# Gated cross-attention block: the inversion of the softmax sums at a later step, SyncE's transfers in another order, and the two rows of maxima in one transfer

### What is the reference?

```python
q = layernorm(x) @ W_Q + b_Q                # x: (4, 1024, 256), 16 heads of 16
k = ctx @ W_K + b_K; v = ctx @ W_V + b_V    # ctx: (4, 154, 256)
sim = einsum('bhqd,bhkd->bhqk', q, k) / sqrt(16)
sim = where(mask, finfo.min, sim)
attn = softmax(sim, axis=-1)
out = einsum('bhqk,bhkd->bhqd', attn, v).reshape(B, LQ, 256)
x = x + tanh(g_xattn) * (out @ W_O + b_O)
h = silu(layernorm(x) @ w_gate.T / 127) * (layernorm(x) @ w_up.T / 127)   # hidden 768
x = x + tanh(g_ffn) * (h @ w_down.T / 127)
```

### What was edited?

`invert` moves from step 2 to step 5 of a half, `residual` from step 7 to 8, and `out_project` from steps 5 and 6 to 6 and 7. `chunk_stats(3)` moves ahead of the loop. In each half SyncE now stacks queries and maxima first, then sends the attention output and fetches it split, then handles the inverses and the new queries, then the maxima, and at last the transposing transfer of an odd half, which was its first. The two rows of maxima go in one transfer instead of two.

```diff
--- before.py
+++ after.py
@@ -379,10 +379,8 @@
 
             def stack_max(n, t):
                 sp.wait_ge(max_bounced[t], 16 * (n + 1))
-                for r in range(2):
-                    row = HEAD_ROWS * r + MAX_ROW
-                    sp.dma_start(q_stack[row:row + 1, n % 2, HALF_PAIRS * t:HALF_PAIRS * (t + 1), :],
-                                 max_scratch[t].rearrange("i r a t q -> r a t i q")[r]).then_inc(max_stacked[t], 16)
+                sp.dma_start(q_stack[MAX_ROW:HEAD_ROWS + MAX_ROW + 1:HEAD_ROWS, n % 2, HALF_PAIRS * t:HALF_PAIRS * (t + 1), :],
+                             max_scratch[t].rearrange("i r a t q -> r a t i q")).then_inc(max_stacked[t], 16)
 
             def bounce_o(half):
                 sp.wait_ge(pv_sb, GROUPS * (half + 1))
@@ -453,52 +451,37 @@
             bounce_max(0, 1)
 
             for c in range(CHUNKS):
-                half = DT * c
-
-                if c == 0:
-                    stack_max(0, 1)
-                elif c + 1 < CHUNKS:
-                    stack_q(c + 1, 1)
-                if c:
-                    stack_max(c, 1)
-                if 2 <= half < DRAM_HALVES + 2:
-                    bounce_inv(half - 2)
-                if 1 <= half < DRAM_HALVES + 1:
-                    bounce_o(half - 1)
-                if c + 4 < CHUNKS:
-                    load_x(c + 4)
-                if c + 2 < CHUNKS:
-                    bounce_q(c + 2, 0)
-                if 2 <= half < DRAM_HALVES + 2:
-                    spread_inv(half - 2)
-                if 1 <= half < DRAM_HALVES + 1:
-                    split_o(half - 1)
-                if c + 1 < CHUNKS:
-                    bounce_max(c + 1, 0)
-
-                half += 1
-                if c + 3 < PREPARED:
-                    transpose_x(c + 3)
-                if c + 2 < CHUNKS:
-                    stack_q(c + 2, 0)
-                if c + 1 < CHUNKS:
-                    stack_max(c + 1, 0)
-                if 2 <= half < DRAM_HALVES + 2:
-                    bounce_inv(half - 2)
-                if half < DRAM_HALVES + 1:
-                    bounce_o(half - 1)
-                if c in (3, 4):
-                    sp.dma_start(wi_gu[:, :, c - 3, :], rows((w_gate_t, w_up_t)[c - 3])).then_inc(weights_loaded, 16)
-                if c == 5:
-                    sp.dma_start(wi_d[:], rows(w_down_t)).then_inc(weights_loaded, 16)
-                if c + 2 < CHUNKS:
-                    bounce_q(c + 2, 1)
-                if 2 <= half < DRAM_HALVES + 2:
-                    spread_inv(half - 2)
-                if half < DRAM_HALVES + 1:
-                    split_o(half - 1)
-                if c + 1 < CHUNKS:
-                    bounce_max(c + 1, 1)
+                for t in range(DT):
+                    half = DT * c + t
+
+                    if t and c + 2 < CHUNKS:
+                        stack_q(c + 2, 0)
+                    if c and not t and c + 1 < CHUNKS:
+                        stack_q(c + 1, 1)
+                    if c and not t or half == 0:
+                        stack_max(c, 1)
+                    if t and c + 1 < CHUNKS:
+                        stack_max(c + 1, 0)
+                    if 1 <= half < DRAM_HALVES + 1:
+                        bounce_o(half - 1)
+                    if not t and c + 4 < CHUNKS:
+                        load_x(c + 4)
+                    if t and c in (3, 4):
+                        sp.dma_start(wi_gu[:, :, c - 3, :], rows((w_gate_t, w_up_t)[c - 3])).then_inc(weights_loaded, 16)
+                    if t and c == 5:
+                        sp.dma_start(wi_d[:], rows(w_down_t)).then_inc(weights_loaded, 16)
+                    if 1 <= half < DRAM_HALVES + 1:
+                        split_o(half - 1)
+                    if 2 <= half < DRAM_HALVES + 2:
+                        bounce_inv(half - 2)
+                    if c + 2 < CHUNKS:
+                        bounce_q(c + 2, t)
+                    if 2 <= half < DRAM_HALVES + 2:
+                        spread_inv(half - 2)
+                    if c + 1 < CHUNKS:
+                        bounce_max(c + 1, t)
+                    if t and c + 3 < PREPARED:
+                        transpose_x(c + 3)
 
             sp.wait_ge(xt_landed, 16 * (PREPARED - 2))
 
@@ -835,6 +818,7 @@
                     if t == 1 and v in (1, 4):
                         q_low(1, v // 4)
                 max_rows(0, t)
+            chunk_stats(3)
 
             for c in range(CHUNKS):
                 for t in range(DT):
@@ -842,16 +826,14 @@
                     for k in range(STEPS):
                         if k < UNITS and c + 1 < CHUNKS:
                             max_unit(c + 1, t, k)
-                        if k == 2 and 2 <= half < DRAM_HALVES + 2:
+                        if k == 5 and 2 <= half < DRAM_HALVES + 2:
                             invert(half - 2)
                         if k == 5 and c + 2 < CHUNKS:
                             q_low(c + 2, t)
-                        if k == 7 and c >= 2:
+                        if k == 8 and c >= 2:
                             residual(c - 2, t, acc[1])
                         if k == 8 and c + 1 < CHUNKS:
                             max_rows(c + 1, t)
-                        if k == 9 and half == 0:
-                            chunk_stats(3)
                         if k == 9 and t == 1 and c + 4 < PREPARED:
                             chunk_stats(c + 4)
                         if half == HALVES - 2 and k == 3:
@@ -917,7 +899,7 @@
             def scores(c, t, k):
                 half, b, parity = DT * c + t, c // PER_BATCH, c % 2
                 if k == 0:
-                    pe.wait_ge(max_stacked[t], 32 * (c + 1))
+                    pe.wait_ge(max_stacked[t], 16 * (c + 1))
                 if STEPS * half + k >= 2:
                     pe.wait_ge(exp_done, STEPS * half + k - 1)
                 r = k % 2
@@ -1064,11 +1046,11 @@
                                 else:
                                     pe.wait_ge(q_lo_done, DT + 1)
                             q_project(c + 2, t, [k - 3])
-                        if k in (5, 6) and c >= 2:
-                            if k == 5:
+                        if k in (6, 7) and c >= 2:
+                            if k == 6:
                                 pe.wait_ge(pv_sb, GROUPS * half)
                                 pe.wait_ge(at_mult, DT * (c - 1))
-                            out_project(c - 2, t, acc[1], [k - 5])
+                            out_project(c - 2, t, acc[1], [k - 6])
                         if k == 8:
                             if c + 2 < CHUNKS:
                                 pe.wait_ge(q_lo_done, DT * (c + 2) + t + 1)
```

### Where does the old version spend its time?

How to read it: one execution, slowest core, us unless ns; L and a number is a source line. 1 busy time by engine, 2 the same in 40 slices (tenths; PEclk the granted TensorE clock), 3 DMA queues, 4 the chain that set the end, 5 groups by cost and what they waited for, 6 DMA issues and landing times. The chain is left out here.

```text
span 410.5 us, 6605 instructions
## 1 busy us (share of the span) xinstructions
PE 350.5 (85%) x2430; PEld 166.3 (40%) x2430; DVE 266.6 (65%) x520; ACT 183.2 (45%) x341; POOL 149.1 (36%) x126
## 2 busy tenths in 40 slices
PE   0969289399799979996994989979999999999983
PEld 0644032132234423431342332464656656656652
DVE  4966747665657855785784762237987887884661
ACT  1333045265626652665363663616453453443430
POOL 6389205742183461750813921102334134130000
PEclk9997657757968995899797995999999999999999
DMA  7577352659759598587586533000212412413111
GB/s 224 162 185 180 103 104 87 144 141 198 205 160 212 134 223 234 151 178 228 150 201 180 146 121 108 27 0 2 52 54 50 104 52 52 102 46 57 53 52 55
DMA packets 72659, 50.47 MB, mean 123 GB/s; under 512 B 40680, under 2 KB 64664, under 8 KB 72624
## 3 DMA queue, kind: packets, MB, share of 16 engines
q1 hardware_dynamic: 71856, 49.60, 47.3%
q0 software_dynamic: 208, 0.15, 0.4%
q10 hardware_dynamic: 560, 0.26, 0.2%
HBM read 23.42 MB, written 19.17 MB: 104 GB/s over the span
## 5 line engine op out<-in xcount | busy, mean ns | idle before, releaser
L630 ACT ACTIVATE probs<-st_bank 128x512 f32<-128x512 f32 x160 | 91.3, 602 | 98.9 <-PE st_bank L927 81.3
L791 DVE TENSOR_REDUCE neg_max<-mx 128x4 f32<-128x616 f32 x128 | 96.6, 788 | 52.7 <-PE mx L912 52.0
L912 PE MATMUL mx<-k_stack,q_stack 49*128 49x154 f16 x512 | 58.2, 260 | 23.2 <-DVE neg_max L791 19.8
L927 PE MATMUL st_bank<-q_stack,k_stack 50*128 50x512 f16 x128 | 47.5, 443 | 15.5 <-DMA q_stack<-max_scratch 11.3
L582 POOL TENSOR_TENSOR att_t<-num,inv 128x512 f32<-128x512 f32 x14 | 17.7, 1265 | 99.1 <-issue 64.6
L1438 DVE SCALAR_TENSOR_TENSOR n_hidden<-n_up_bank,n_silu 128x512 f32<-128x512 f32 x48 | 32.6, 680 | 29.0 <-PE n_up_bank L1465 25.3
L1389 ACT ACTIVATE n_silu<-n_gate_bank 128x512 f32<-128x512 f32 x48 | 27.9, 595 | 51.8 <-PE n_gate_bank L1465 51.7
L1465 PE MATMUL n_gate_bank<-xt,w_gu 128*128 128x512 f16 x192 | 49.3, 379 | 1.8 <-PEq L342 1.8
L1465 PE MATMUL n_up_bank<-xt,w_gu 128*128 128x512 f16 x192 | 49.3, 379 | 0.0
L940 PE MATMUL acc<-probs,v_full 128*32 128x512 f32 x256 | 42.6, 745 | 0.0
L912 PEld LDWEIGHTS mx<-k_stack,q_stack 49*128 49x128 f16 x512 | 24.8, 102 | 40.5 <-DVE neg_max L791 27.7
(11 more groups left out here) (130 smaller groups left out, 455.9 us busy)
## 6 DMA issues: line engine op xcount, KB each, us to landing
o_scratch<-ou SPq DMA_DIRECT2D x14, 512.0 KB, 3.2
q_stack<-q_scratch SPq DMA_DIRECT2D x32, 192.0 KB, 3.9
x_sb<-in_x_dram SPq DMA_DIRECT2D x8, 512.0 KB, 5.0
q_scratch<-q_hi SPq DMA_DIRECT2D x32, 128.0 KB
num<-o_scratch SPq DMA_DIRECT2D x14, 256.0 KB
inv<-r_scratch SPq DMA_DIRECT2D x14, 256.0 KB
out_dram<-x_sb SPq DMA_DIRECT2D x7, 512.0 KB, 3.3
q_scratch<-q_lo SPq DMA_DIRECT2D x16, 128.0 KB
```

The costliest lines, as they stand in the source:

```text
L630: act.activation(probs[:, k, :], st_bank[k % 2][:, :], ACT.Exp, scale=EXP_SCALE).then_inc(exp_done, 1)
L791: dve.tensor_reduce(neg_max[:, t, :, UNIT_PAIRS * w:UNIT_PAIRS * (w + 1), tile], mx[v % 2][:, :, 0:UNIT_PAIRS * KEYS].rearrange("q r (a k) ...
L912: last = pe.matmul(mx[v % 2][:, r, KEYS * a:KEYS * a + KEYS], q_stack[rows, parity, p, P * tile:P * tile + P], k_stack[rows, p, b, 0:KEYS] ...
L927: last = pe.matmul(st_bank[r][:, :], k_stack[rows, p, b, 0:FULL], q_stack[rows, parity, p, :], start=True, stop=True)
```

### How fast was the old version?

| | before |
|---|---|
| median of 3 runs | 413.06 us (410.31 to 413.77) |
| profiled execution, own time | 412.14 us |
| its span | 410.5 us |
| TensorE matmul busy | 350.5 us (85%) |
| VectorE busy | 266.6 us (65%) |
| ScalarE busy | 183.2 us (45%) |
| GpSimd busy | 149.1 us (36%) |
| mean granted clock, share of full | 0.877 |

### What happened to the run time?

New time over old: 1.0214, so slower.

| | before | changed |
|---|---|---|
| median | 412.38 us (4 runs, 410.31 to 413.77) | 421.46 us (4 runs, 418.66 to 422.56) |
| ratio | | 1.0214, 95% interval 1.0146 to 1.0283 |
| span of the profiled execution | 410.5 us | 417.0 us |
| TensorE matmul busy | 350.5 us | 339.4 us |
| mean granted clock, share of full | 0.877 | 0.892 |

A forecast was written before the change was run, and what follows sets the result against it. Two kinds of waits, not an engine, were taken as the bound: VectorE's for sums SyncE sent late, and stacking held behind the transposing transfer. 413 - 5.8 - 10 + 7 = 404 us, range 393 to 415 us.

The forecast's parts named there:

- its first part: Start of the loop: stacking sent ahead of the transposing transfer makes TensorE's 5.82 us of idle time nearly vanish, 5.8 us saved.
- TensorE's idle stretch before the first stacked maxima: TensorE idle 5.82 us before 81.61 us, stacking held behind the transposing transfer; predicted nearly to vanish.
- VectorE's early wait for the sums: VectorE at step 2 of a half: inversion moved to step 5 finds the sums landed, 10 us saved.
- the term of the added wait: Query projection waits for the transposing transfer, now last in odd halves: 15 us in all, charged at 7 us net.
- three parts: Issue near the next half's start, about 3 us in each of five chunks; partial overlap, 7 us net; last two free.
- The other side: SyncE late ending odd halves; block lands 6 us late in five chunks, 30 us against 16 saved; 419 us; slower 0.15.
- The single transfer of maxima: In each half, one transfer instead of two saves SyncE 0.6 us, off the path.

### Why was the prediction wrong?

The main cause of the outcome is SyncE's new order of transfers. It cost 29.2 us (392.3 us with the old order, 421.5 with the new), while the rest of the change gained 17.8. The move in it that counts most puts the transposing transfer, the DMA that turns the normalised input for the query projection, in last place: moved there alone, in a kernel with the old order and the later steps, it took the kernel from 392.3 to 421.2 us. It is not the only one. With the transposing transfer at the head and the rest of the new order kept, the kernel took 413.3 us, 21.0 more than with the old order, so the two losses overlap, and undoing one of them wins little (8.2 us for the transfer alone, 3.5 or less for one of the trips).

- **The size of the gain was right; the reason given for its first part was not.** The prediction counted 5.8 us for TensorE's idle stretch before the first stacked maxima, saved because the stacking goes ahead of the transposing transfer, and 10 us for VectorE's early wait for the sums: 15.8 us in all. With SyncE's old order and everything else of the change the kernel ran at 392.3 us against 410.1 us before, a gain of 17.8 us (ratio 0.957, interval 0.950 to 0.964). VectorE's waits for the sums went from 22.3 to 5.8 us and the waits of TensorE's maxima for VectorE from 19.5 to 3.1 us. But in that kernel the stacking still stands behind the transposing transfer, and the idle stretch is gone all the same. Before, SyncE held the first transposing transfer of the loop for 10.0 us, until 74.13 us, for an input that waited for the statistics of chunk 3 on VectorE, at the end of the first half:

```profile
63.62 1.36 DVE L709 BATCH_NORM_STATS2 stats<-x_sb 128x6 f32<-128x256 f32 x4
...
71.98 2.13 POOL L567 TENSOR_TENSOR x<-xh,x 128x1024 f16<-128x1024 f32 x1
```

With the statistics ahead of the loop, the kernel of 392.3 us:

```profile
47.34 1.36 DVE L707 BATCH_NORM_STATS2 stats<-x_sb 128x6 f32<-128x256 f32 x4
...
62.40 1.74 SPq L357 DMA_TRANSPOSE xt<-x  x1
```

Its chunk 1 starts at 71.36 us instead of 81.61. The later inversion first acts in chunk 1, the later residual and out projection in chunk 2, so none of them made these 10.2 us: they come from the early statistics or the single transfer of maxima. They are half of the 20.5 us between the spans of the two traces; the other 10.3 us are near the 10 counted for the inversion. This is read from one trace of each kernel; no run tried the parts one by one. The right sum is in part luck.

- **The step that failed is the term of the added wait, charged at 7 us net; SyncE's new order cost 29.2 us, and the transposing transfer in last place made 29.0 by itself.** Of its three parts two were off.
  - The prediction put the issue of the transfer at about the start of the next half. In the changed kernel SyncE issued it 2.1, 4.4, 2.0, 2.8 and 3.9 us after that start, as the starts of the halves in the timeline show, so with 5.2 us to land the projection began 6.4 to 9.3 us into the half and not at about 5.3: TensorE waited 27.1 us in five stops, not 15. The sequence of SyncE had not been added up. The maxima were ready before the half ended, and SyncE sent them 1.9 to 4.7 us later. What held it were its own waits for the two trips through DRAM, 62.8 us instead of 8.8, which the prediction put at nothing.
  - It let 8 of the 15 us fall where VectorE's waits had been. The size held, though those waits were mostly gone: in chunks 1 to 5 the changed kernel took 144.8 us and the 392.3 us kernel 127.1, so the 27.1 us of stops cost 17.7, and some 9 us fell on other idle time of TensorE.
  - It let the cost end with these five chunks. In the last two, where no projection waits, the changed kernel took 42.7 us to the start of the last half and the 392.3 us kernel 36.5, with one stop of 5.8 us for the product with late inverses where the other had 2.9.
- **The wait is also no fixed cost: it can feed back.** TensorE stops at step 3, the inversion of the sums on VectorE at step 5 comes later, SyncE waits for it, and its next transposing transfer is late again. With the transfer alone moved last SyncE waited 36.4 us for the inversion, against 8.8 us with it at the head, and TensorE 37.3 us for the transposed input, against none from 60 us on. In the changed kernel itself SyncE waited only 4.2 us for the inversion; there the uncovered trips kept it late.
- **The clock is not what makes the loss.** In an even half with a 6.1 us stop the granted clock was 0.73 of full, and 1.00 in the odd half behind it, but in the 392.3 us kernel an even half without such a stop had 0.62. Over chunks 1 to 5 the matmuls were busy 113.5 us in the 392.3 us kernel and 113.3 in the one with the transfer moved last, whose stretch is 26.6 us longer: all of it is idle time of TensorE. In the changed kernel they were busy 115.8 us there, 2.3 more, of a stretch 17.7 us longer. The Trainium skill, page "TensorE: Matmul & The Clock Gate", Part 1, says that the throttled state is the default and that activity releases it; the odd half at 1.00, with matmuls busy 10.1 of 10.2 us, agrees, and the 0.62 beside matmuls busy 16.3 of 17.9 us is not explained by it.
- **The other side was named with the right mechanism and nearly the right time:** SyncE itself late, 419 us. It was given a chance of 0.15. The issue times and landings that decide it stood in the trace of before.
- **SyncE's uncovered round trips are a second cause.** Covering the trip of the attention output, with the transposing transfer still last, changed 421.5 to 418.0 us, which is not clear of the noise; with the transfer at the head it was worth 14.1 us (413.3 to 399.2 us). With the transfer last the projection is late anyhow, and SyncE waits for the inversion (38.8 us) instead of the trip. The Trainium skill, page "DMA: Bandwidth & Descriptors", section "Anatomy of one DMA", states that a transfer's wait for a semaphore happens on the sequencer that issues it, before it is dispatched; that is where the 62.8 us stand here.
- **What is left** between 399.2 us and 392.3 us is the rest of the order: the inverse sent ahead of the attention output, its fetch ahead of that of the split output, each with more between it and what it waits for. Which of these it is was not tried.
- The single transfer of maxima was held to be off the path. No run tested it alone.

### What carries over to other kernels?

Before moving a transfer later in a queue that issues in order, add up that queue over one period, issues and waits, and compare the landing with the moment of first use in the next period; here 2.6 us of room stood against 5.2 us of landing and 2.0 to 4.4 us of lateness. A wait added ahead of a step that the same queue waits for later can be a loop and not a constant; here covering another wait of the queue gained 3.5 us or less while the transfer stood last, and 14.1 us once it did not. When a stop has gone, look for what released it: the idle stretch laid to the order of two transfers went away with the order unchanged. When one commit changes steps of the engines and order of the queue, time them apart: here they were worth -18 and +29 us.

### What did the runs show of the hardware?

The issue of a transposing transfer kept SyncE for long and unequal times: 2.9 to 3.8 us in the changed kernel, 3.0 to 6.0 us with it last in the old order, where a plain transfer took 0.3 to 0.7 us as a rule. And the granted clock stood at 0.62 of full over a half of 17.9 us in which matmuls were busy 16.3 us, with no stop for a transfer, and at 1.00 in the next one; this is the kernel of 392.3 us:

```profile
142.75:160.66 17.91, 16.30 (x94) 5.48 (x95) 8.48 (x14) 7.20 (x13) 9.23 (x7) 0.62 0.63 185
160.66:170.94 10.28, 10.21 (x98) 4.13 (x96) 9.04 (x17) 7.09 (x13) 3.77 (x3) 1.00 0.86 216
```

At the lower level the same matmuls take longer and so count as busy: in the changed kernel two matmuls of the query projection took 0.59 us at 94.25 us, at the upper level, and 1.03 us at 110.11 us, at the lower. What brought the clock down in that half the runs do not settle.
